# q and k parts stored as stack images in DRAM, condition products on another engine, and a new order of transfers and projections

**Profile.** The page is one execution under the profiler, slowest core; times in us unless marked ns, Lnnn a source line. Parts: engine busy times, 40 slices in busy tenths (PEclk is TensorE's granted clock), DMA queues, the critical chain, the costliest instruction groups (busy, mean ns, idle before and its releaser), DMA issues.

```text
span 820.1 us, 11150 instructions
## 1 busy us (share of the span) xinstructions
PE 734.3 (90%) x3942; PEld 423.9 (52%) x3942; DVE 564.8 (69%) x654; ACT 502.4 (61%) x848; POOL 144.5 (18%) x124
## 2 busy tenths in 40 slices
PE   7888949998999999999999889899998799888984
PEld 5746413333333333333343348677776576666763
DVE  4367537887888788788996416555858657879673
ACT  4444637776777777777878754346446654566551
POOL 4157210111020110000005825420220011001010
PEclk9879969999999999999999979999999999999998
DMA  6526873282563737342022212210000000000001
GB/s 184 178 90 169 212 168 112 81 157 76 125 143 84 185 92 138 125 72 40 7 60 71 72 34 66 76 52 0 1 1 0 1 1 0 26 1 0 26 1 51
DMA packets 41958, 61.09 MB, mean 74 GB/s; under 512 B 23344, under 2 KB 25520, under 8 KB 38384
## 3 DMA queue, kind: packets, MB, share of 16 engines
q1 hardware_dynamic: 41904, 60.39, 28.9%
HBM read 43.20 MB, written 15.34 MB: 71 GB/s over the span
## 4 chain that ended last, share of the span: by engine, by line
PE 69%; DVE 11%; ACT 8%; issue 5%; DMA 3%; SPq 2%; POOL 1%; ACTq 0%; DVEq 0%; POOLq 0%
PE ps L1660 15%; PE ps L1676 14%; PE ps L343 9%; PE ps L345 8%; PE ps L344 8%; PE ps L1615 7%; DVE neg_max L1287 2%; ACT probs L1028 2%; PE ps L1638 2%; DVE std L1364 2%; SPq L597 2%; DMA q_st<-max_parts 1%; PE ps L1756 1%; ACT hyp_sb L1042 1%; PE ps L1815 1%
## 5 line engine op out<-in xcount | busy, mean ns | idle before, releaser
L1287 DVE TENSOR_REDUCE neg_max<-ps 128x1 f32<-128x1024 f32 x256 | 302.6, 1219 | 87.8 <-PE ps L1615 87.5
L1028 ACT ACTIVATE probs<-ps 128x512 f32<-128x512 f32 x512 | 267.2, 604 | 98.6 <-PE ps L1660 98.5
L1660 PE MATMUL ps<-q_st,k_st 50*128 50x512 f32 x384 | 147.0, 457 | 17.5 <-DMA q_st<-max_parts 10.9
L1676 PE MATMUL ps<-probs,v_aug 128*17 128x512 f32 x1024 | 138.6, 614 | 0.7 <-ACT probs L1028 0.7
L1660 PEld LDWEIGHTS ps<-q_st,k_st 50*128 50x128 f32 x384 | 65.6, 187 | 127.9 <-ACT probs L1028 104.6
L1615 PE MATMUL ps<-k_st,q_st 48*128 48x512 f32 x384 | 119.1, 450 | 11.9 <-ACT hyp_sb L1042 7.5
L1615 PEld LDWEIGHTS ps<-k_st,q_st 48*128 48x128 f32 x384 | 54.6, 191 | 27.7 <-ACT hyp_sb L1042 11.9
L343 PE MATMUL ps<-up_hi,n_hi 128*128 128x512 f32 x128 | 56.5, 441 | 4.1 <-DVE ht L1424 4.0
L343 PE MATMUL ps<-n_hi,ffn_hi 128*128 128x512 f32 x128 | 55.8, 436 | 0.8 <-issue 0.8
L1402 DVE TENSOR_TENSOR gf<-act_sb,ps 128x512 f32<-128x512 f32 x32 | 21.9, 684 | 46.0 <-ACT act_sb L1115 45.7
L345 PE MATMUL ps<-up_lo,n_hi 128*128 128x512 f32 x128 | 51.9, 406 | 0.0
(11 more groups left out here) (191 smaller groups left out, 1176.5 us busy)
## 6 DMA issues: line engine op xcount, KB each, us to landing
hyp_w<-in_hyp SPq DMA_DIRECT2D x16, 1024.0 KB, 5.9
d_qk<-qk_sb SPq DMA_DIRECT2D x24, 256.0 KB, 3.7
q_st<-d_qk SPq DMA_DIRECT2D x30, 128.0 KB, 4.4
k_st<-d_qk SPq DMA_DIRECT2D x30, 128.0 KB, 7.4
unit_raw<-in_ffn SPq DMA_DIRECT2D x8, 384.0 KB, 6.0
x_t<-in_x SPq DMA_DIRECT2D x4, 512.0 KB, 5.9
d_qk<-qk_more SPq DMA_DIRECT2D x8, 256.0 KB, 2.6
d_o<-av_sb SPq DMA_DIRECT2D x64, 32.0 KB
```

What stands on the lines that cost most here:

```text
L1028: nc.scalar.activation(probs[:, score_slot(m)], ps[:, ST_BANK + m % 3, :], ACT.Exp, scale=SCALE).then_inc(exp_done, 1)
L1287: nc.vector.tensor_reduce(neg_max[:, u % 2, col:col + 1], ps[:, bank:bank + 2, :].rearrange("p h x -> p (h x)"), axis=AX.X, op=ALU.max, ne ...
L1660: nc.tensor.matmul(ps[:, ST_BANK + m % 3, :], k_st[slot][to, key:key + P], q_st[slot][to, at:at + CH], start=True, stop=True).then_inc(st_ ...
L1676: last = nc.tensor.matmul(ps[32 * j:32 * j + HD + 1, AV_BANK, :], v_aug[:, quad // NQ * KT + kt, quad % NQ * JH + j, :], probs[:, score_sl ...
```

**Starting point.**

| | before |
|---|---|
| time, median of 3 runs | 819.87 us |
| time of the profiled execution | 821.95 us |
| its span on the core | 820.1 us |
| TensorE matmul busy | 734.3 us, 90% |
| VectorE busy | 564.8 us, 69% |
| ScalarE busy | 502.4 us, 61% |
| GpSimd busy | 144.5 us, 18% |
| DMA, mean over the span | 74 GB/s, 61.09 MB |

**Reference program.**

```
gamma, beta, alpha = cond @ W.T ...        # cond is 2 x 64, W is 256 x 64; eight such products
h = gamma * rmsnorm(x) + beta
q, k, v = split(h @ Wq.T), split(h @ Wk.T), split(h @ Wv.T)   # 16 heads of 16
attn = softmax(scale * q @ k.T)
x = x + alpha * (attn @ v) @ Wo.T
x = x + f_alpha * (silu(h2 @ gate.T) * (h2 @ hidden.T) @ out.T + out_b)
...
```

**Change tried.**

- The q and k parts go to DRAM as `d_im`, already in the order of a stack (three parts each, so a part that occurs twice is stored twice): three stores per projected tile in place of two, and a stack is loaded with four DMAs in place of twelve. The first stack, filled before by 24 DMAs from SBUF to SBUF, goes through DRAM too. The rows of ones are copied by DMA.
- Six of the eight condition products leave TensorE; GpSimd makes them as products and a tree of sums, after the last low part of q and k. Their inputs lie where `down` is loaded later, so `down` waits for them.
- TensorE starts the rows before the spreads of chunks 2 and 3, and the parts of the projections are dealt evenly to the 13 pairs of rows.
- SyncE sends the maxima of unit 1 before the second generated-weight group, stack 2 and `down`; stores 10 and 11 come behind stack 1.
- The copies of the weights on ScalarE, the low parts on GpSimd and the first table load are put in another order.

```diff
-        d_qk = nc.dram_tensor("d_qk", (2, 2, QUADS * 2 * HD, 2, 2, CH), F32).ap()
+        d_im = nc.dram_tensor("d_im", (2, 3, QUADS, 2, HD, 2, 2, CH), F32).ap()
...
         def max_bank(n):
 
-            return (4, 6, 2)[n % 3] if n < LEAD else MAX_BANK + 2 * (n % 2)
+            return (4, 6, 2)[n % 3] if 6 <= n < LEAD else MAX_BANK + 2 * (n % 2)
...
-                def first_stack(n, part):
+                def store_parts(n):
...
+                    quad = (c // 2) * NQ + (m % 2) * 2
                     for part, made in ((0, (qk_hi, n + 1)), (1, lo_made(n))):
                         sp.wait_ge(*made)
-                        sp.dma_start(d_qk[m // 2, part, row:row + 4 * HD, c % 2],
-                                     qk_slot(n)[:, part].bitcast(F32)).then_inc(qk_kept(n), 16)
+                        for g, held in enumerate((Q_PARTS, K_PARTS)[m // 2]):
+                            if held == part:
+                                sp.dma_start(
+                                    d_im[m // 2, g, quad:quad + 2, :, :, c % 2].rearrange(
+                                        "q t r p x -> (q t r) (p x)"),
+                                    qk_slot(n)[:, part].bitcast(F32)).then_inc(qk_kept(n), 16)
...
+                def first_q(c):
+
+                    sp.wait_ge(qk_kept(3 * c), PARTS_INC)
+                    at = slice(2 * c * CH, 2 * (c + 1) * CH)
+                    for t in range(2):
+                        src = d_im[0, :, 0, t, :, c].rearrange("g r p x -> g r (p x)")
+                        sp.dma_start(q_st[0][64 * t:64 * t + ROWS, at].bitcast(F32),
+                                     src).then_inc((first_loaded, second_loaded)[c], 16)
+
+                def first_k():
...
+                        sp.wait_ge(qk_kept(n), PARTS_INC)
+                    sp.wait_ge(ones_set, 2)
+                    for t in range(2):
+                        src = d_im[1, :, 0, t].rearrange("g r c p x -> g r (c p x)")
+                        sp.dma_start(k_st[0][64 * t:64 * t + ROWS].bitcast(F32),
+                                     src).then_inc(first_loaded, 16)
...
+                def load_ones(slot):
+
+                    for t in range(2):
+                        at = slice(64 * t + ROWS, 64 * t + MROWS)
+                        sp.dma_start(k_st[slot][at].bitcast(F32),
+                                     k_st[0][at].bitcast(F32)).then_inc(stack_loaded[slot], 16)
 
                 def load_stack(quad):
 
                     for n in range(4 * (quad // 2), 4 * (quad // 2) + 4):
                         sp.wait_ge(qk_kept(n), PARTS_INC * (1 if n < 8 else n // 4))
                     slot = slot_of(quad)
-                    for w, (buf, which) in enumerate(((q_st, Q_PARTS), (k_st, K_PARTS))):
...
-                                    stack_loaded[slot], 16)
+                            src = d_im[w, :, quad, t].rearrange("g r c p x -> g r (c p x)")
+                            sp.dma_start(buf[slot][64 * t:64 * t + ROWS].bitcast(F32),
+                                         src).then_inc(stack_loaded[slot], 16)
...
                 load_x(0)
-                sp.dma_start(condw[:, 0:2 * D], condw_in[:, 0:2 * D]).then_inc(cond_loaded, 16)
+                sp.dma_start(condw[:], condw_in).then_inc(cond_loaded, 16)
                 sp.dma_start(cond[:], cond_in).then_inc(cond_loaded, 16)
...
-                sp.dma_start(condw[:, 2 * D:], condw_in[:, 2 * D:]).then_inc(rest_loaded, 16)
                 load_x(3)
+                store_parts(0)
+                store_parts(1)
+                first_q(0)
+                store_parts(2)
+                first_k()
+                store_parts(3)
+                first_q(1)
                 sp.dma_start(ident32[:], ident_in).then_inc(ident_loaded, 16)
+                sp.dma_start(wo_raw[:], wo_in).then_inc(wo_loaded, 16)
                 sp.dma_start(vecs[:], vecs_in).then_inc(vecs_loaded, 16)
-                sp.wait_ge(ones_set, 2)
-                for n in range(4):
-                    first_stack(n, 0)
-                    first_stack(n, 1)
-                sp.dma_start(wo_raw[:], wo_in).then_inc(wo_loaded, 16)
-                for n in range(10):
+                sp.dma_start(condt[:], condt_in).then_inc(condt_loaded, 16)
+                sp.dma_start(condb[:], condb_in).then_inc(condt_loaded, 16)
+                for n in range(4, 10):
                     store_parts(n)
                 load_neg(0)
...
-                for n in range(12, 16):
+                for n in range(10, 16):
                     store_parts(n)
                 sp.wait_ge(hypc_zeroed, 1)
                 sp.dma_start(hyp_c[0:NCOND, 0:B], cond_in).then_inc(hypc_loaded, 16)
                 sp.dma_start(hyp_c[NCOND:P, B:2 * B], cond_in).then_inc(hypc_loaded, 16)
-                sp.wait_ge(neg_loaded, 32)
-                sp.dma_start(down[:], down_in).then_inc(down_loaded, 16)
-                sp.wait_ge(cond_ready, 1)
-                sp.wait_ge(w_lo_done, 3)
+                sp.wait_ge(pre_ready, 1)
+                sp.wait_ge(w_lo_done, 4)
                 sp.wait_ge(h_lo_done, KD * NCH - 2)
                 for n in range(12, 16):
                     sp.wait_ge(qk_kept(n), PARTS_INC * 3)
-                sp.wait_ge(ones_set, 6)
-                load_stack(2)
-                for n in range(2):
-                    load_group(n)
+                load_group(0)
                 load_unit(0)
...
+                    if u == 0:
+                        load_group(1)
+                        load_ones(2)
+                        load_stack(2)
+                        sp.wait_ge(cv_done, B)
+                        sp.dma_start(down[:], down_in).then_inc(down_loaded, 16)
                     if u + 1 < UNITS:
                         sp.wait_ge(neg_loaded, 32 * (u + 2))
...
-                def set_ones(slot):
-
-                    for t in range(2):
-                        nc.gpsimd.memset(k_st[slot][64 * t + 32:64 * t + 64].bitcast(F32),
-                                         1.0).then_inc(ones_set, 1)
-                    pool.wait_ge(ones_set, 2 * slot + 2)
+                def conditioning_vectors():
+
+                    pool.wait_ge(condt_loaded, 32)
+                    step = 0
+                    for b in range(B):
+                        if b:
+                            pool.wait_ge(cv_done, b)
+                        nc.gpsimd.tensor_tensor(
...
+                            pool.wait_ge(cond_step, step)
+                            nc.gpsimd.tensor_tensor(cond_prod[:, :, 0:n], cond_prod[:, :, 0:n],
+                                                    cond_prod[:, :, n:2 * n],
+                                                    ALU.add).then_inc(cond_step, 1)
+                            step += 1
+                            n //= 2
+                        pool.wait_ge(cond_step, step)
+                        nc.gpsimd.tensor_tensor(
+                            cv[:, AA:].rearrange("p m k b -> p (m k) b")[:, :, b:b + 1],
+                            cond_prod[:, :, 0:1], cond_prod[:, :, 1:2], ALU.add).then_inc(cv_done, 1)
...
+                for k in range(KD):
+                    low_of_h(2, k)
                 for n in range(4, 16):
                     low_of_qk(n)
+                    if n == 5:
+                        for k in range(KD):
+                            low_of_h(3, k)
...
-                set_ones(2)
+                conditioning_vectors()
                 pool.wait_ge(qk_ready, 16)
                 pool.wait_ge(v_ready, 8)
                 for i in range(QUADS):
                     split_unit(i)
+                    if i == 1:
+                        conditioning_scalars()
...
                     root1(c)
-                for n in range(2, 4):
-                    copy_v(n)
-                for c in (2, 3):
-                    high_of_h(c)
-                    full_h(c)
-                    for n in range(2 * c, 2 * c + 2):
-                        high_of_qk(n)
-                        copy_of_qk(n)
-                act.wait_ge(wo_loaded, 16)
-                nc.scalar.copy(wo_hi[:], wo_raw[:]).then_inc(w_hi_done, 1)
-                for n in range(8, 16):
+                copy_v(2)
+                act.wait_ge(table_loaded, 1)
+                nc.scalar.activation(rooted[:], eps[:, 0:1], ACT.Exp).then_inc(table_loaded, 1)
+                high_of_h(2)
+                full_h(2)
+                copy_v(3)
+                high_of_qk(4)
+                copy_of_qk(4)
+                high_of_h(3)
+                high_of_qk(5)
+                copy_of_qk(5)
+                full_h(3)
+                for n in range(6, 16):
                     high_of_qk(n)
                     copy_of_qk(n)
-                act.wait_ge(vecs_loaded, 16)
-                act.wait_ge(cv_done, 1)
-                for k in range(KD):
-                    nc.scalar.activation(tar[:, k, :], cv[:, LIN, k, :], ACT.Tanh,
```

(189 more changed lines are left out.)

4 lines of the change are left out of this document (removed).

**Forecast.** The prediction took TensorE's wait for unit 1's maxima and the start to hold the kernel up. It summed 10 us there, 5 at the start and 1 from the clock: 16 off 819.9, or 804 us, range 797 to 812.

**Effect.** Run time went up by 10.6%.

The changed kernel takes 907.38 us (median of 4 runs, 904.25 to 912.75), the kernel before 820.12 us beside it; the ratio is 1.106 with a 95% interval of 1.0996 to 1.1124. The profiled execution took 906.2 us, its span is 904.4 us.

What follows compares the result with a forecast made beforehand.

Steps and rivals of the forecast that it cites:

- TensorE stands still before unit 1: Before unit 1's scores: its maxima fly 11.44 us queued behind big loads; moved ahead, about 2 us, saving 10 us.
- the first stack makes a round trip through DRAM: At the start: the trip replaces 24 short issues (8.16 us for twelve); first row no more than 2 us earlier.
- stores 10 and 11 behind stack 1 can delay the last projections by some microseconds: At the last projections: a possible cost of some microseconds, set against the gains at the start.
- the start gains 5 us net: From 36 to 86 us: even dealing wins at most 9 us, waits and condition products go; net 5 us.
- behind unit 2 nothing on the path changes: After unit 2: no change on the path, so no gain or loss was counted there.
- The sum of 16 us off: Whole kernel: 10 us at unit 1, 5 at the start, 1 from the clock, off 819.9 us.
- The way to the other side: First row 8 us later, projections 6 us more, maxima still waiting 8 of 11 us; near 831 us; slower: chance 0.04.

**Why the prediction was wrong.**

The main cause of the loss is the shape of the new stack loads. A stack is what TensorE multiplies for the scores: the parts of q and k for one group of heads, 1.5 MB in four DMAs. Each of these is one DMA whose pattern begins with the three parts of the image, and while such DMAs ran, three sixteenths of the DMA engines' time was busy: 0.19, at 77 GB/s. A stack of four DMAs of 384 KB would take about 20 us at that rate (an estimate from these two numbers), and what was issued behind it landed late: 8 KB of maxima after 16.64 us, a store of 256 KB after 24.68 us. With every load cut into three DMAs of 16 rows and nothing else changed, the kernel took 820.87 us instead of 907.38: 86.5 us. Later stacks cut by columns instead, twice as many loads but still with the three ahead, left it at 895.01 us and at 0.19. With 48 rows ahead the first k stack ran at 0.91 of the engines and landed in 6.03 us instead of 15.65, while stores with 4 ahead ran at 0.26.

The Trainium skill states this on its page "DMA: Bandwidth & Descriptors", in "Why a DMA increments its semaphore by 16 and not by 1": the number of engines is the largest one up to 16 that divides the slowest dimension (other than 1) of both patterns, and a DMA issued by SyncE gets the lowest-numbered engines. The traces agree with the first for 3, 4 and 48 ahead (0.19, 0.26 and 0.91); that all these loads share the same engines no row shows directly, but maxima that fly 16.64 us while the engines are 0.19 busy fit it.

A second cause is tied up with the first: two tiles' stores (10 and 11) that the change put behind a stack. With them moved back and the slow loads kept, the kernel took 881.31 us, 26.1 us less than changed; with the loads cut as well, 804.98 us. The first score came at 96.1 us instead of 122.1 by the move alone, while first to last score stayed long (444.8 us). The two gains overlap and cannot be added.

Point by point:

- Forecast: TensorE stands still before unit 1 because its maxima are queued behind big loads; moved ahead, they land in about 2 us and 10 us are saved. The mechanism was right: before, unit 1 waited 10.9 us, and in the changed kernel it does not wait at all. But the load of a later stack, put behind these maxima, now stood ahead of those of unit 2, which waited 12.2 us. With the loads cut no unit waits, and from first to last score the kernel took 380.9 us instead of 393.9, 13.0 less.
- Forecast: the first stack makes a round trip through DRAM in place of 24 short issues, and the first row starts "no more than 2 us earlier". This is the step that failed first. The forecast compares issues and gives no term to the flight of the new loads; the sum has it at nothing. The first k stack was in flight for 15.65 us and the first row came at 48.2 us instead of 35.8. With the loads cut the flight was 5.63 us and the row came at 36.9. Even then TensorE waited 7.6 us for this stack, so the round trip has a price of its own; TensorE reached the first row earlier than before, as work ahead of it was moved, and that hid most of it.
- Forecast: stores 10 and 11 behind stack 1 can delay the last projections by some microseconds; the start gains 5 us net. The right place, but mis-sized. In the changed kernel TensorE stands there for 31.6 us, and with the loads cut still for 18.1 us, because the buffer of tile 14 of q and k is free only when store 10 has landed. That put the first score at 97.9 us instead of 85.1 and gave back all that the maxima had won: 820.87 us is no change. With these two stores ahead of stack 1 as well, the stop shrank to 5.1 us and the kernel took 804.98 us.
- Forecast: behind unit 2 nothing on the path changes. Wrong, by the same missing term: all later stacks are loaded in the new form, and the maxima of six units, from unit 2 on, came late by 48.2 us in total, where one unit had waited 10.9 us before. These waits make 37.3 of the 46.8 us that the change cost from first to last score; the other 9.5 us were not taken apart.
- The sum of 16 us off, 804 us, was met by the kernel with loads cut and stores moved (804.98 us). There the first score came at 84.8 us, though, 0.3 us sooner than before, so the 5 us at the start were not won; of 16.7 us in the span, 14.3 came from first to last score and 2.1 behind it. That the total fits is in part luck.
- The way to the other side named a late first row, late stores and maxima that still wait, but priced them at 11 us, not 87. It missed the cause that makes all three large.

The moves of the condition products, the even dealing of the projections and the orders on ScalarE and GpSimd were not tried one by one.

**What to carry to other kernels.**

When DMAs are merged, read the pattern from its first dimension, since a small one can be dear even if the bytes per DMA grow: the first k stack landed in 15.65 us with 3 ahead, in 5.63 us as DMAs with 16 rows ahead and in 6.03 us with 48. Check the stores as well; a layout that gave the loads 48 rows gave the stores 4, and the kernel took 886.36 us. Where TensorE waits for a transfer, look at the DMA share: here a wait at 0.19 or 0.26 was a matter of shape, and the one at 0.82 of order. And before a store is moved back in a queue, ask which buffer it frees and who writes there next.

**What the runs showed of the hardware that was not expected.**

- With 3 and with 4 ahead the rate of one engine is the same: 77 GB/s on three is 25.7 GB/s each, 102 on four is 25.5. It is not so for the loads with 48 rows ahead, where 170 GB/s at 0.91 of sixteen is 11.7 GB/s each, so the share alone does not give the speed; why was not looked into.
- A load on few engines also holds up the issue. Four DMAs of 64 KB each (the denominators' `d_r`) took 12.81 us to issue in the changed kernel; with the loads of 48 rows such a group took 2.00 to 3.38 us, and in the kernel before 1.92 to 3.08, as in this row of it (columns: start us, us, queue, line, tiles, count):

```profile
330.49 2.00 SPq L653 DMA_DIRECT2D d_r<-den_inv  x4
```

- The granted clock fell to 0.50, the lower of its two levels, while TensorE stood from 86 to 107 us. It was still 0.50 when the matmuls began again, and 0.98 in the next 5 us, so a stop makes the matmuls right behind it slower too; what part of the 46.8 us such stretches make was not taken apart:

```profile
110.00:115.00 5.00, 2.66 (x12) 2.63 (x12) 0.00 (x0) 2.15 (x4) 2.03 (x2) 0.50 0.44 170
115.00:120.00 5.00, 5.00 (x36) 3.80 (x36) 4.03 (x4) 1.29 (x3) 4.61 (x7) 0.98 0.62 227
```
